# A message-passing layer: node ranges of 32, products on parts of TensorE's array, and cycles of 20 gathered and 4 picked tiles

## What was changed

Ranges are 32 nodes in place of 48, one for each 2 tiles, so a group of 4 tiles has two ranges and two slices of A. The z of a step becomes four products of 64 rows each (32 of one-hot, 32 of edge features), on the lower and the upper half of the array in turn. The sums are turned round: the one-hot (32 columns) is the stationary operand and the messages with a column of ones (129 columns) stream, and each of up to four ranges has its own 32 columns of the array. The result stands with nodes on the partitions, so it is turned by a transpose before the fold through W2; the column of ones replaces the accumulated counts of VectorE. A cycle is 5 steps (20 gathered tiles) in slots 0, 2, 3, 5 and 6, and the 8 runs as before; there are 128 cycles, 126 of them with a picked group. Sets A (two groups), B (two groups), C (one group and the picked one) and D (an early group) are summed and folded as one. In each slot TensorE's z, sums, turns and folds now all stand ahead of its run. z has one PSUM buffer of two banks in place of two of one bank; indices are copied once a cycle; gathers have 10 buffers of 4 tiles. Loops hold two cycles.

```diff
-SLOTS = 4
-ROWS = 8
-WIN = 48
+HALF = 2
+STEPS = 5
+BODY = 2
+STEP_AT = (0, 2, 3, 5, 6)
+SLOTS = STEPS
+ROWS = BODY * STEPS
+WIN = 32
 EPS = 1e-5
 PAD_NODE = 64
-PERIOD = 8
+RUNS = 8
 BLOCKS = 9
 RUN_PARTS = (6, 5)
 PARTS = sum(RUN_PARTS)
...
-LEAD = 4
-STEP_TILES = (4, 3)
-TWO_STEPS = sum(STEP_TILES)
-LEAD_TILES = LEAD // 2 * TWO_STEPS
-GATHER_TILES = PERIOD // 2 * TWO_STEPS
-CYCLE_TILES = GATHER_TILES + TILES
-CYCLES = 95
-EXTRA = 4
-EXTRA_TILES = EXTRA // 2 * TWO_STEPS
+CYCLES = 128
+ITEMS = 126
+GATHER_TILES = STEPS * TILES
+CYCLE_GROUPS = STEPS + 1
+CYCLE_TILES = CYCLE_GROUPS * TILES
 PAD_TILES = 3
 COUNT_PIECES = 16
-ALL_TILES = EARLY * TILES + LEAD_TILES + CYCLES * CYCLE_TILES - TILES + EXTRA_TILES
+ALL_GROUPS = EARLY + CYCLES * STEPS + ITEMS
+ALL_TILES = ALL_GROUPS * TILES
 
 
...
+            def gather_group(m, it):
+                c, i, rows = m // STEPS, m % STEPS, rows_of(m)
+                for t in range(TILES):
+                    n = i * TILES + t
+                    pool.indirect_dma_start(
+                        rows[:, t, 0:hidden], None, b_table,
+                        bass.IndirectOffsetOnAxis(ap=idx[:, c % BODY, n:n + 1], axis=0)).then_inc(gathered[m % ROWS], 16)
+
+            def gather_cycle(c, it):
+                pool.wait_ge(idx_ready, cycle_of(c, it) + 1)
                 pool.sem_inc(waited)
-                for t in range(step_tiles(k)):
-                    pool.indirect_dma_start(
-                        rows[:, t, :], None, b_table,
-                        bass.IndirectOffsetOnAxis(ap=idx[:, u, t:t + 1], axis=0)).then_inc(gathered[u], 16)
-
...
+            def copy_sums(c, kind, it):
+                n, part = set_of(c, kind, it), nodes_of(c, kind)
+                act.wait_ge(summed, n + 1)
+                if c or kind != "A":
+                    act.wait_ge(turned, n)
+                    act.wait_ge(b2_ready, n)
+                nc.scalar.copy(sums[0:part, :], ps_sum[0:part, :]).then_inc(sums_copied, 1)
+
+            def copy_turned(c, kind, it):
+                n, part = set_of(c, kind, it), nodes_of(c, kind)
+                if c or kind != "A":
+                    act.wait_ge(folded, n)
+                act.wait_ge(sums_copied, n + 1)
                 act.sem_inc(waited)
-                r = e_row * (k % 2)
-                nc.scalar.activation(b2_deg[r:r + WIN, k // 2 % 2, :], b2_bc[0:WIN, :], ACT.Copy, scale=deg[:, u:u + 1]
+                nc.scalar.activation(b2_deg[0:part, :], b2_bc[0:part, :], ACT.Copy, scale=sums[0:part, hidden:r_cols]
                                      ).then_inc(b2_ready, 1)
...
+            def make_hot_t(m, it):
+                u, half = m % SLOTS, group_of(m, 0) * 2
+                dve.wait_ge(dst_loaded[u], 16 * fill_of(m, it) + 16)
+                dve.wait_ge(loaded[u], 48 * fill_of(m, it) + 48)
+                if m >= SLOTS:
+                    dve.wait_ge(z_ready, step_of(m - SLOTS, it) + 1)
+                for h, row in enumerate((0, P - WIN)):
+                    node = first_node[h * quad:(h + 1) * quad, ds(it * (2 * BODY * CYCLE_GROUPS) + half + h, 1)]
+                    hot = nc.vector.tensor_scalar(lhs[row:row + WIN, u, :], dst_bc[h * quad:(h + 1) * quad, u, :], node, None,
+                                                  ALU.is_equal)
+                hot.then_inc(hott_ready, 1)
+
+            def add_z(m, it):
+                dve.wait_ge(z_ready, step_of(m, it) + 1)
+                dve.wait_ge(gathered[m % ROWS], 16 * TILES * (it + m // ROWS) + 16 * TILES)
+                z = rows_of(m)[:, :, 0:hidden].rearrange("p (h t) c -> p h t c", h=2)
+                nc.vector.tensor_tensor(z, ps_z, z, ALU.add).then_inc(z_added, 1)
+
+            def add_set(c, kind, it):
+                n = 0
+                for what, m, _ in members(c, kind, 0):
+                    group, scale = (m, BODY) if what == "early" else (
+                        (group_of(m, 0) if what == "gathered" else p_group(m, 0)), BODY * CYCLE_GROUPS)
+                    for h in range(2):
+                        base = dve.value_load(base_i[0:1, ds(it * (2 * scale) + 2 * group + h, 1)],
+                                              min_val=0, max_val=n_nodes - WIN)
+                        if n == 0:
+                            dve.wait_ge(folded, set_of(c, kind, it) + 1)
+                        if n or c or kind != "A":
+                            dve.wait_ge(out_added, adds_before(c, kind, it) + n)
+                        nc.vector.tensor_tensor(out_sb[:, ds(base, WIN)], ps_out[:, n * WIN:(n + 1) * WIN],
+                                                out_sb[:, ds(base, WIN)], ALU.add).then_inc(out_added, 1)
+                        n += 1
 
             def key_hot(t, c, it):
...
-            def make_z(k, it):
-                s, u = it * PERIOD + k, k % SLOTS
-                pe.wait_ge(hott_ready, s + 1)
-                if k >= 2:
-                    pe.wait_ge(z_added, s - 1)
-                for t in range(step_tiles(k)):
-                    mm = nc.tensor.matmul(ps_z[:, k % 2, t * P:(t + 1) * P], lhs[:, u, t * P:(t + 1) * P],
-                                          rhs[:, u, :], start=True, stop=True)
+            def make_z(m, it):
+                u = m % SLOTS
+                pe.wait_ge(hott_ready, step_of(m, it) + 1)
+                if m:
+                    pe.wait_ge(z_added, step_of(m - 1, it) + 1)
+                for t in range(HALF):
+                    for h in range(2):
+                        mm = nc.tensor.matmul(ps_z[:, h, t, :], lhs[h * hi:(h + 1) * hi, u, t * P:(t + 1) * P],
+                                              rhs[h * hi:(h + 1) * hi, u, :], start=True, stop=True)
                 mm.then_inc(z_ready, 1)
 
-            def make_sums(k, it):
-                s, u = it * PERIOD + k, k % SLOTS
-                pe.wait_ge(r_ready, s + 1)
-                for t in range(step_tiles(k)):
-                    mm = nc.tensor.matmul(ps_sum[:, k % 2 * WIN:(k % 2 + 1) * WIN], rows_of(k)[:, t, :], onehot[:, u, t, :],
-                                          start=(t == 0), stop=(t == step_tiles(k) - 1))
+            def halves_of(what, m):
+                hot, r = (onehot[:, m % SLOTS, :, :], rows_of(m)) if what == "gathered" else (p_onehot, p_r)
+                return [(hot[:, h * HALF:(h + 1) * HALF, :], r[:, h * HALF:(h + 1) * HALF, :]) for h in range(2)]
+
+            def make_sums(c, kind, it):
+                n, last_m = set_of(c, kind, it), None
+                for what, m, _ in members(c, kind, 0):
+                    if what == "gathered":
+                        last_m = m
+                    else:
+                        place = place_e(m, it) if what == "early" else place_p(m, it)
+                        pe.wait_ge(p_dst_hot, place + 1)
+                        pe.wait_ge(p_r_ready, place + 1)
+                if last_m is not None:
+                    pe.wait_ge(hot_ready, step_of(last_m, it) + 1)
+                    pe.wait_ge(r_ready, step_of(last_m, it) + 1)
+                if kind == "B" and not has_early(c):
+                    pe.wait_ge(turn_copied, n)
+                if c or kind != "A":
+                    pe.wait_ge(sums_copied, n)
+                pieces = [x for what, m, _ in members(c, kind, 0) for x in halves_of(what, m)]
+                for t in range(HALF):
+                    for q, (hot, r) in enumerate(pieces):
+                        mm = nc.tensor.matmul(ps_sum[q * quad:(q + 1) * quad, :], hot[:, t, :], r[:, t, :],
+                                              start=(t == 0), stop=(t == HALF - 1))
                 mm.then_inc(summed, 1)
 
-            def fold(k, it):
-                pe.wait_ge(sums_copied, it * (PERIOD // 2) + k // 2 + 1)
-                nc.tensor.matmul(ps_out, w2_sb[:], sums[:], start=True, stop=False)
-                nc.tensor.matmul(ps_out, b2_deg[:, k // 2 % 2, :], pair_ident[:], start=False, stop=True
+            def turn_sums(c, kind, it):
+                n, part = set_of(c, kind, it), nodes_of(c, kind)
+                pe.wait_ge(sums_copied, n + 1)
+                pe.sem_inc(waited)
+                nc.tensor.transpose(ps_turn[:, 0:part], sums[0:part, 0:hidden], ident[0:part, 0:part]).then_inc(turned, 1)
+
+            def fold(c, kind, it):
+                n, part = set_of(c, kind, it), nodes_of(c, kind)
+                if c or kind != "A":
+                    pe.wait_ge(out_added, adds_before(c, kind, it))
+                pe.wait_ge(turn_copied, n + 1)
+                nc.tensor.matmul(ps_out[:, 0:part], w2_sb[:], sums_t[:, 0:part], start=True, stop=False)
+                nc.tensor.matmul(ps_out[:, 0:part], b2_deg[0:part, :], ident[0:part, 0:part], start=False, stop=True
                                  ).then_inc(folded, 1)
 
             def run_p(r, c, it):
-                n, t, q = c + it, r // 2, r % 2
+                t, q = r // 2, r % 2
                 if r >= 2 or c:
```

(221 more changed lines are left out.)

673 lines of the change are left out of this document (277 added, 396 removed).

## The computation

```python
h = jnp.maximum(_layernorm(x, axis=-1), 0.0)          # x: 12500 x 48
x_i, x_j = h[dst], h[src]                             # 400000 edges, sorted by dst
tmp = jnp.concatenate([x_i, x_j, edge_attr], axis=1)  # 48 + 48 + 32
m = jax.nn.relu(tmp @ W1 + b1)                        # 400000 x 128
msg = m @ W2 + b2                                     # 400000 x 48
out = x + jax.ops.segment_sum(msg, dst, num_segments=12500)
```

## Where the time went without the edit

| | before |
|---|---|
| device time, median of 3 | 3464.95 us |
| the profiled execution: time, span | 3465.18 us, 3463.3 us |
| TensorE (PE) busy | 3225.6 us, 93% |
| VectorE (DVE) busy | 2552.2 us, 74% |
| ScalarE (ACT) busy | 2066.9 us, 60% |
| GpSimd (POOL) busy | 2611.5 us, 75% |
| mean granted TensorE clock | 0.991 |
| HBM over the span | 110 GB/s |

### Its profile

How to read it: one execution, slowest core, us unless ns; L and a number is a source line. 1 busy time by engine, 2 the same in 40 slices (tenths; PEclk the granted TensorE clock), 3 DMA queues, 4 the chain that set the end, 5 groups by cost and what they waited for, 6 DMA issues and landing times.

```text
span 3463.3 us, 95063 instructions
## 1 busy us (share of the span) xinstructions
PE 3225.6 (93%) x21992; PEld 2902.7 (84%) x21992; DVE 2552.2 (74%) x5906; ACT 2066.9 (60%) x7414; POOL 2611.5 (75%) x2766
## 2 busy tenths in 40 slices
PE   7799999999999999999999999999999999999998
PEld 7699999988888888888888888888888888888887
DVE  8777777877777777777777777777777777777774
ACT  6466666665556565656565655556565556565653
POOL 7777777777777777777777777777777777777776
PEclk9999999999999999999999999999999999999996
DMA  9544343443334343433333333333333333333334
GB/s 282 129 109 111 109 109 110 108 107 102 107 102 106 101 107 102 106 102 105 102 107 102 105 103 104 103 104 105 101 106 102 107 102 106 101 107 102 107 100 104
DMA packets 286659, 380.48 MB, mean 110 GB/s; under 512 B 90916, under 2 KB 190549, under 8 KB 285542
## 3 DMA queue, kind: packets, MB, share of 16 engines
q1 hardware_dynamic: 198342, 201.58, 20.2%
q0 software_dynamic: 88064, 177.91, 20.2%
q10 hardware_dynamic: 208, 0.49, 0.1%
HBM read 362.58 MB, written 17.04 MB: 110 GB/s over the span
## 4 chain that ended last, share of the span: by engine, by line
POOL 65%; issue 23%; PE 9%; POOLq 1%; DMA 1%; DVE 0%; ACT 0%; SPq 0%; DVEq 0%; ACTq 0%
POOL gath L546 31%; POOL gath_more L546 17%; POOL key_sb L546 17%; PE ps L1327 3%; PE ps L1303 2%; PE ps L1311 1%; PE ps L1277 1%; POOLq L543 1%; DMA gath<-b_table,idx 0%; PE ps L1350 0%; PE ps L1358 0%; POOLq L559 0%; POOLq L544 0%; PE ps L1317 0%; POOL early_c L534 0%
## 5 line engine op out<-in xcount | busy, mean ns | idle before, releaser
L546 POOL DMA_INDIRECT gath<-b_table,idx x1344 | 1270.2, 945 | 409.7 <-issue 408.5
L1327 PE MATMUL ps<-h_tab,p_hot 128*128 128x480 f32 (+1 forms) x6768 | 1544.4, 372 | 0.0
L1327 PEld LDWEIGHTS ps<-h_tab,p_hot 128*128 128x128 f32 x6768 | 1205.4, 189 | 81.3
L690 ACT ACTIVATE work<-ps,work 128x80 f32<-128x80 f32 x4136 | 1035.0, 405 | 206.1 <-PE ps L1327 201.0
L1303 PE MATMUL ps<-rhs,lhs 96*128 96x128 f32 x5376 | 780.3, 286 | 205.5 <-DVE gath L1018 80.2
L1303 PEld LDWEIGHTS ps<-rhs,lhs 96*128 96x128 f32 x5376 | 684.9, 194 | 309.2 <-issue 288.0
L546 POOL DMA_INDIRECT gath_more<-b_table,idx x672 | 634.6, 944 | 204.8 <-issue 203.9
L546 POOL DMA_INDIRECT key_sb<-b_table,idx x672 | 634.2, 944 | 204.9 <-issue 204.3
L1009 DVE TENSOR_SCALAR_CACHE_REDUCE lhs<-nodes 48x512 f32<-48x512 f32 (+1 forms) x768 | 520.1, 677 | 24.9
L1018 DVE TENSOR_TENSOR gath<-ps,gath 128x512 f32<-128x512 f32 (+1 forms) x384 | 239.8, 625 | 402.4 <-DMA gath<-b_table,idx 384.3
L1042 DVE TENSOR_TENSOR p_hot<-work,ps 128x1152 fp32r<-128x1152 f32 x376 | 506.5, 1347 | 3.0
(11 more groups left out here) (138 smaller groups left out, 2940.3 us busy)
## 6 DMA issues: line engine op xcount, KB each, us to landing
nodes<-dst_row SPq DMA_DIRECT2D x494, 96.0 KB
nodes<-dst_row SPq DMA_DIRECT2D x384, 72.0 KB
lhs<-in_edge_t SPq DMA_DIRECT2D x384, 64.0 KB
work<-key_row SPq DMA_DIRECT2D x94, 256.0 KB
gath<-b_table,idx POOLq DMA_INDIRECT x1344
lhs<-in_edge_t SPq DMA_DIRECT2D x384, 48.0 KB
rhs<-a_table SPq DMA_DIRECT2D x768, 24.0 KB
gath_more<-b_table,idx POOLq DMA_INDIRECT x672
```

Source lines behind the costliest of these rows:

```text
L546: pool.indirect_dma_start(rows[:, t, :], None, b_table, bass.IndirectOffsetOnAxis(ap=idx[:, u, t:t + 1], axis=0)).then_inc(gathered[u], 16)
L690: m = nc.scalar.activation(p_sel[:, t % 2, :, at_j], ps_run[:, q, j * words:(j + 1) * words], ACT.Copy, scale=p_mask[:, at_j, t:t + 1])
L1327: mm = nc.tensor.matmul(ps_run[:, q, 0:m * words].rearrange("p (j w) -> p j w", j=m), p_hot[:, t % 2, i, :], h_tab[:, first:first + BLOCKS ...
```

## Forecast, written ahead of the run

GpSimd's gathers were taken as the bound (floor about 3315 us, 24.9 us per cycle), with TensorE and VectorE close. 128 cycles x 25.6 + 32 for early cycles + 110 = 3419, say 3415 us; range 3320 to 3570.

## Timing with the edit

New time over old: 1.3126, so slower.

The changed kernel takes 4551.86 us against 3465.81 us, a ratio of 1.3126 (95% interval 1.3111 to 1.314): 1086 us slower, where 50 us of gain were forecast.

The account below looks back on a forecast made before the run.

Parts of the forecast that it names:

- three engines near 25 us: Steady cycle: GpSimd's gathers 24.9 us, TensorE and VectorE (estimated 22) close to it, so 25.6 us per cycle was expected.
- the three that were summed: Busy time per cycle of GpSimd's gathers, TensorE and VectorE, taken as near 25 us each.
- forecast as 22 us per cycle: VectorE's busy time: 25.6 us per old cycle, estimated 22 for a new one, as four key comparisons of 1.35 us stay.
- forecast 2 us longer: The 16 cycles with an early group: 2 us more each than the steady 25.6 us, 32 us in the sum.
- 110 us for start and end: Last term of the forecast sum, 110 us added to the cycles.
- The risk that was named: TensorE: parts overlap little or each shape change costs 0.2 us and more; 27 us a cycle, kernel 3600 us; slower 0.36.
- a half and a quarter were forecast: TensorE, if products on different array parts overlap: z halves and the sums fall to a quarter, 4 us against 11 without.
- 16.4, 4 and 3 us for its products: TensorE per cycle: 72 picking products 16.4 us; z and sums with overlap 4; folds, turns and picked group's z about 3.
- The gain that was forecast: GpSimd's chain: 2560 gathered tiles in place of 2688, at 1.247 us each, take 160 us off; floor about 3315 us.

## Looking back

### Why the prediction was wrong

**The direction was wrong: slower by 31%, where 1.4% faster was forecast.** The main cause is SyncE's serial queue of loads. A step's loads cost it 4.1 us where they cost 2.0, and the load of the source keys, which VectorE compares for the one-hots of the picked tiles, written behind those of a cycle's last step in both kernels, now came too late: once a cycle VectorE waited for the keys and TensorE for VectorE. In the kernel before, SyncE reached that load early and waited 87.6 of 1200 us for the keys' buffer; in the changed one it never did, and in the cycle looked at the load went 6.5 us after the buffer was free. Moving the key load ahead of the last step's loads, with nothing else changed, took the kernel from 4551.86 to 4063.03 us, 489 of the 1086 us lost. Leaving out the slices of table A from the same queue, with nothing else changed, gave 4182.81 us, 369 less. The two overlap and are not to be added.

**The step that failed is "With three engines near 25 us I expect 25.6 us per cycle".** It took the cycle from the engines' busy time, with no term for a wait between them, and never asked SyncE, whose issues are in no engine's busy time. A cycle of its issues, run without a gap, took 26.7 us; the eight steps of before took 16 us of a cycle of 34.9. With the keys early, output adds to fixed columns and four cycles a loop, SyncE never waited in 1200 us and the cycle was 27.6 us: a fourth limit above the three that were summed. With the slices of A left out as well it was 25.4 us. So the engines themselves allow about the 25.6 us that were forecast, but only with needed work left out (the slices of A and VectorE's register loads): the queue and the waits that hang on it were the missing terms. Even that kernel took 3613.29 us, 4.2% more than the one before.

**The second missing term is the in-order list of VectorE.** Its busy time was forecast as 22 us per cycle and is 21.5 (774.70 us over 36.1 cycles). Around it stand waits. The keys cost 3.8 us a cycle. Four output adds in a row with a register load before each left gaps of up to 0.67 us, 4.5 us a cycle; with fixed columns in their place, and nothing else changed, the kernel took 4237.6 us, 314 less. The kernel before had its two register loads ahead of a pair of adds, behind 0.61 to 0.74 us of other work. Behind each wait TensorE's z stands too: z has one buffer, and the products of a step need the add of the step before. A second buffer was not tried; with all four edits in one kernel (keys early, fixed columns, four cycles a loop, no slices of A) TensorE waited 15.6 of 1200 us at the products of z.

**The loop's turn was not priced.** With bodies of two cycles the instruction queue moved 356 packets in place of 29, and VectorE stood 3.0 us at each turn. Four cycles a loop, with nothing else changed, gave back 56 us (4496.1 us): half the turns, though the queue moved more, 576 packets. In the traces the stillness stands once a turn; what the engine does in it no trace shows. With VectorE's 12 register loads a cycle left out and bodies of two cycles it was gone and the packets were 62. With the same left out and bodies of four cycles it was back, 11 times in 1200 us.

**The early cycles were forecast 2 us longer and are 14 us longer than the steady ones.** They were 47.4 us, a loss of 317 us against the forecast. Two groups' loads pass through one buffer, behind a step's loads on SyncE. Moving the keys alone left them at 47.0 us. Leaving out the slices of A brought them to 40.7. The 13 us that remain above 27.6 fit the waits for the groups' loads (115.5 us in 380 us), but no kernel took those away: this part is read, not shown. The forecast's 110 us for start and end, which came from no row, were some 75.

**The fall of the clock is a consequence.** TensorE's granted clock was 0.89 while it stood still 6.1 us a cycle, 0.96 with the key load alone moved (that wait then 2.1 us a cycle, 89.5 of 1200), and 1.00 with the queue relieved and the waits gone. Behind a wait of 7.20 us (2527.54 us), eight products of z took 1.23 us in place of 0.71. What the clock alone cost was not measured apart.

**The risk that was named did not come.** The slower side was put on parts of the array that overlap little or cost 0.2 us a change of shape, 27 us a cycle. Eight products of z on two halves took 0.71 us against 1.13 for eight on 96 rows before, and sixteen of the sums, of eight tiles, 0.65 us against 0.99 for eight, of four tiles: z fell to 0.63 of its time and the sums of a tile to a third, where a half and a quarter were forecast. In the changed kernel's trace the products of two groups, on different parts, start 0.02 us apart (2515.30 and 2515.32 us), and two of either last 0.30 us. The forecast puts TensorE near 25 us a cycle: 16.4, 4 and 3 us for its products, 23.4 in all, and the rest for the changes of shape. That rest and the 0.2 us a change were the author's estimate, and no run shows them; the cycle of the kernel with all four edits, every change of shape in it, took 25.4 us, and TensorE was busy 24.1 us of it.

**The gain that was forecast was not collected.** 2560 gathers at 1.247 us need 3192 us. In the changed kernel GpSimd waited 311.1 of 1200 us for indices, as these are copied only when the sums of a cycle's first slot are done, and so it followed the cycle in place of setting it. With all four edits a gather went every 1.27 us and that wait was 17.9 us.

### What to carry to other kernels

Before shortening a cycle, add up the issuing queue of each DMA engine like any engine: number of loads times issue time from the queue's own timeline, register loads included, and the latest load that a consumer waits for, with what stands ahead of it. A wait for a late load stops all that the engine has listed behind it: here VectorE waited 4.00 us for the keys, its add of z, listed behind, came only at 2526.79 us, and TensorE had then stood 7.20 us for it. Place such a load where its buffer becomes free, not where its turn in the program falls: here that gave 489 us. When one period gets shorter by a quarter, every wait that was hidden in the old period has to be looked up again.

### What the runs showed of the hardware that was not expected

- A load of two pieces cost SyncE's queue 0.60 to 0.66 us to issue where one of one piece cost 0.32 to 0.38, at the same 64 KB for the edges. Two slices of A with their register loads took from 2513.54 to 2516.30 us, 2.8 us, for 32 KB.
- A register load between two adds of VectorE opened a gap of up to 0.67 us in the changed kernel; with fixed columns, four adds without them took 0.83 us in all (0.18 us each alone).
- VectorE stood 3.0 us at a loop's turn with bodies of two cycles. With 12 register loads fewer a cycle in its list this was gone; with these left out and bodies of four cycles it was back (33.4 us, 11 times), and SyncE then stood 3.0 us at its own turn.
- Sixteen products on four parts of 32 columns took 0.58 us from the first one's start to that of the next operation, 36 ns each.
